# Graph-network kernel: sums stored at their block's place, a pipelined projection, and first loads issued in the sorting phase

**Trace summary.** How to read it: one execution, slowest core, us unless ns; L and a number is a source line. 1 busy time by engine, 2 the same in 40 slices (tenths; PEclk the granted TensorE clock), 3 DMA queues, 4 the chain that set the end, 5 groups by cost and what they waited for, 6 DMA issues and landing times. The chain is left out here.

```text
span 9889.2 us, 169619 instructions
## 1 busy us (share of the span) xinstructions
PE 6787.5 (69%) x35186; PEld 4696.2 (47%) x35186; DVE 7751.8 (78%) x22195; ACT 4776.4 (48%) x9303; POOL 6421.5 (65%) x5433
## 2 busy tenths in 40 slices
PE   2776638888748888857888871354465446899996
PEld 1554425555435555435555541221122222899996
DVE  7776649999849999948999973398889888566664
ACT  0221127777727777737888861222232223344442
POOL 0777756666637666636666646298889866566664
PEclk9999999999969999969999985677788678555555
DMA  3111126666756666756666685764556454332234
GB/s 100 25 26 25 26 63 164 164 163 162 144 75 163 163 164 163 152 79 160 173 177 174 175 126 187 274 211 174 193 179 213 170 191 147 62 59 59 58 59 38
DMA packets 1664726, 1305.76 MB, mean 132 GB/s; under 512 B 1393011, under 2 KB 1462851, under 8 KB 1639939
## 3 DMA queue, kind: packets, MB, share of 16 engines
q1 hardware_dynamic: 1459266, 1025.41, 34.0%
q0 software_dynamic: 173568, 269.81, 16.7%
q10 hardware_dynamic: 31680, 8.12, 0.4%
HBM read 767.45 MB, written 535.24 MB: 132 GB/s over the span
## 5 line engine op out<-in xcount | busy, mean ns | idle before, releaser
L1080 POOL DMA_INDIRECT got<-table_conv,rec x2880 | 2771.0, 962 | 1469.0 <-issue 1201.0
L1401 POOL DMA_INDIRECT edges_by_src<-held_meta,held_place x782 | 1819.3, 2326 | 547.0 <-DMA held_place<-held_slots 310.7
L1101 PE MATMUL ps_count<-hot_src,hot 128*128 128x500 f16 (+1 forms) x6720 | 1622.4, 372 | 427.8 <-DVE snap L1222 421.9
L704 POOL DMA_INDIRECT got<-table_heads,rec x880 | 876.0, 995 | 548.3 <-DMA rec<-edges_by_src 294.1
L1185 ACT ACTIVATE hot_src<-distance,ones 128x1500 f16<-128x1500 f32 (+1 forms) x720 | 1173.0, 1629 | 24.6
L333 POOL DMA_INDIRECT edges_by_dst<-send,slots x782 | 857.2, 1096 | 480.7 <-DVE send L514 242.9
L1101 PEld LDWEIGHTS ps_count<-hot_src,hot 128*128 128x128 f16 x6720 | 639.2, 109 | 981.5 <-issue 650.4
L1567 PE MATMUL ps_dense<-dense_tiles,table_nodes 128*65 128x512 f32 (+1 forms) x2100 | 848.9, 557 | 252.2 <-DVE dense_tiles L1659 252.2
L1204 DVE TENSOR_SCALAR hot_src<-column,rec 128x1000 f16<-128x1000 f16 (+3 forms) x2160 | 1009.8, 474 | 0.0
L1222 DVE TENSOR_TENSOR snap<-snap,ps_count 128x1000 f32<-128x1000 f32 (+1 forms) x720 | 904.1, 1256 | 111.1 <-DMA edge_totals<-snap 110.4
L1178 ACT ACTIVATE distance<-column,rec 128x1000 f32<-128x1000 f16 (+1 forms) x720 | 848.2, 1178 | 0.0
(11 more groups left out here) (274 smaller groups left out, 15965.4 us busy)
## 6 DMA issues: line engine op xcount, KB each, us to landing
edge_totals<-snap SPq DMA_DIRECT2D x480, 500.0 KB
dense_tiles<-edge_counts SPq DMA_DIRECT2D x150, 1600.0 KB
edge_totals<-snap SPq DMA_DIRECT2D x240, 600.0 KB
dense_tiles<-edges_absent SPq DMA_DIRECT2D x150, 800.0 KB
attr<-edges_by_dst SPq DMA_DIRECT2D x720, 64.0 KB
got<-table_conv,rec POOLq DMA_INDIRECT x2880
edge_counts<-dense_tiles SPq DMA_DIRECT2D x25, 1600.0 KB
dense_tiles<-edge_totals SPq DMA_DIRECT2D x12, 3200.0 KB
```

Of the source, the lines that this page charges most:

```text
L704: pool.indirect_dma_start(got[:, slot, t, :], None, table, bass.IndirectOffsetOnAxis(ap=rec[:, slot, t, 0:1].bitcast(I32), axis=0),).then_ ...
L1080: pool.indirect_dma_start(got[:, slot, t, :], None, table, bass.IndirectOffsetOnAxis(ap=rec[:, slot, t, 0:1].bitcast(I32), axis=0),).then_ ...
L1101: m = pe.matmul(ps_count[:, n, 0:size], hot16[:, sl, :], hot_src[:, sl % 2, t, at:at + size], start=t == 0, stop=t == G - 1)
L1401: pool.indirect_dma_start(self.table, bass.IndirectOffsetOnAxis(ap=self.place[0:part, c:c + 1], axis=0), self.meta[0:part, c, :], None).th ...
```

**Starting point.**

| | before |
|---|---|
| device time, median of 3 runs | 9874.79 us (9862.11 to 9880.99) |
| the profiled execution's own time | 9890.97 us |
| its span | 9889.2 us |
| VectorE busy | 7751.8 us (78%) |
| TensorE busy | 6787.5 us (69%) |
| GpSimd busy | 6421.5 us (65%) |
| ScalarE busy | 4776.4 us (48%) |
| mean granted TensorE clock | 0.842 of full speed |

**Computes.**

```python
q, k, v = x @ Wq + bq, x @ Wk + bk, x @ Wv + bv     # per head
e = edge_attr @ We
kj = k[src] + e
alpha = jnp.sum(q[dst] * kj, axis=-1) / jnp.sqrt(C)
m = segment_max(alpha, dst)
a = jnp.exp(alpha - m[dst])
a = a / (segment_sum(a, dst) + 1e-16)
out = segment_sum(a[..., None] * (v[src] + e), dst)
out = out + x @ Ws + bs                              # then PReLU
```

**Modification.**

- The loads of weights and `x` move out of the first phase into `sort_edges`, where ScalarE's queue issues them; the 50 loads of `x` become four, and only the last block of `x` is zeroed before.
- `project` reads the blocks of `x` directly, turns them in chunks of four blocks, and goes over sets of as many blocks as fill one PSUM bank, with two banks for the turned blocks and four for the products. GpSimd sets the row of ones. The tables go out in two halves.
- `attend_rows` stores each group's sums at its block's place in DRAM, each store after the one before has landed, and brings all blocks back in one transfer at the end of its phase; the 25 gathers and their phase are gone.

```diff
+def first_loads(st, w):
 ...
+    full = (NB - 1) * P
+    for at in (0, D):
+        loads.append((st.x[:, 0:NB - 1, at:at + D], w["x"][0:full, :].rearrange("(b p) c -> p b c", p=P)))
+        loads.append((st.x[0:LAST, NB - 1, at:at + D], w["x"][full:N, :]))
+    return loads
 ...
 def build_constants(nc, st, w):
-            dve.memset(st.x[:, :, :], 0.0).then_inc(zeroed, 1)
+            dve.memset(st.x[:, NB - 1, :], 0.0).then_inc(patterns, 1)
 ...
-        @block.sync
-        def _(sp):
-            sp.wait_ge(zeroed, 2)
-            for dst, src in loads:
-                sp.dma_start(dst, src).then_inc(weights_in, 16)
-            sp.wait_ge(weights_in, 16 * len(loads))
 ...
 def sort_edges(...):
             @block.scalar
             def _(act):
+                loads = first_loads(st, w)
+                for to, come_from in loads:
+                    act.dma_start(to, come_from).then_inc(weights_in, 16)
                 for c in range(EC):
                     act.wait_ge(lo_turned, c + 1)
 ...
+                act.wait_ge(weights_in, 16 * len(loads))
 ...
-def project(nc, st, weights, k_rows, parts, table, q_table, sh, logits=None):
+def project(nc, st, weights, parts, table, q_table, sh):
+    per = 512 // width
+    sets = [range(at, min(at + per, NB)) for at in range(0, NB, per)]
+    TURN, BANKS = 2, 4
+    half = len(sets) // 2
 ...
+            @block.gpsimd
+            def _(pool):
+                pool.memset(xt[D:D + 1, :], 1.0).then_inc(ones_ready, 1)
 
             @block.tensor
             def _(pe):
-                with pe.Fori(0, NB // U) as i:
-                    wait_apart(pe, x_ready, i + 1, carrier)
-                    for u in range(U):
-                        t = pe.transpose(ps_t[0:tr, u, :], xs[:, u, :], st.ident[:, :])
-                    t.then_inc(turned, 1)
-                    pe.wait_ge(xt_ready, i + 1)
-                    for u in range(U):
-                        m = pe.matmul(ps_y[:, u, 0:width], xt[0:k_rows, u, :], weights, start=True, stop=True)
+                def turn(c):
+                    if c >= TURN:
+                        pe.wait_ge(xt_ready, c - TURN + 1)
+                    for k in range(CHUNKS[c][1] // P):
+                        m = pe.transpose(ps_t[0:D, c % TURN, k * P:(k + 1) * P], st.x[:, 4 * c + k, 0:D], st.ident[:, :])
+                    m.then_inc(turned, 1)
+
+                turn(0)
+                turn(1)
+                done = 2
+                pe.wait_ge(ones_ready, 1)
+                for i, blocks in enumerate(sets):
+                    needed = blocks[-1] // 4 + 1
+                    pe.wait_ge(xt_ready, needed)
+                    if i >= BANKS:
+                        pe.wait_ge(stored, len(parts) * (i - BANKS + 1))
+                    for j, b in enumerate(blocks):
+                        m = pe.matmul(ps_y[:, i % BANKS, j * width:(j + 1) * width], xt[0:D + 1, b * P:(b + 1) * P], weights,
+                                      start=True, stop=True)
                     m.then_inc(multiplied, 1)
+                    while done < min(needed + TURN, len(CHUNKS)):
+                        turn(done)
+                        done += 1
 ...
             @block.sync
             def _(sp):
                 if table is not None:
-                    sp.wait_ge(rows_ready, 1)
-                    sp.dma_start(table.rearrange("(b p) w -> p b w", p=P), st.table[:, :, 0:sh.row]).then_inc(table_out, 16)
 ...
+                    middle = sets[half][0]
+                    for sets_done, blocks in ((half, slice(0, middle)), (len(sets), slice(middle, NB))):
+                        sp.wait_ge(stored, len(parts) * sets_done)
+                        sp.dma_start(rows[:, blocks, :], st.table[:, blocks, 0:sh.row]).then_inc(table_out, 16)
+                        sp.dma_start(q_rows[:, blocks, :], st.q[:, blocks, 0:qw]).then_inc(table_out, 16)
+                    sp.wait_ge(table_out, 64)
 ...
 def attend_rows(...):
                         wait_apart(sp, s["merged"], g + 1, s["carrier"])
-                        sp.dma_start(at_group(out, g).rearrange("g p w -> (g p) w"), sums[:, sl, :]).then_inc(kept[sl], 16)
+                        b = graph.block_of(sp, g)
+                        if past(g, 1):
+                            wait_apart(sp, s["sums_kept"], 16 * g, s["carrier"])
+                        sp.dma_start(held_sums[bass.ds(b, 1), :, :].rearrange("b p w -> (b p) w"), sums[:, sl, :]
+                                     ).then_inc(s["sums_kept"], 16)
                         wait_apart(sp, s["snapped"], g + 2, s["carrier"])
                         if past(g, 1):
                             wait_apart(sp, s["counts_kept"], 16 * g, s["carrier"])
-                        b = graph.block_of(sp, g)
 ...
                 pipeline(sp, body, LAG)
-                for k in range(RING):
-                    sp.wait_ge(kept[k], 16 * (groups // RING))
+                sp.wait_ge(s["sums_kept"], 16 * groups)
+                sp.dma_start(st.acc[:, :, 0:VW], held_sums.rearrange("b p w -> p b w")).then_inc(s["collected"], 16)
                 sp.wait_ge(s["counts_kept"], 16 * groups)
+                sp.wait_ge(s["collected"], 16)
 ...
                         if past(g, RING):
-                            dve.wait_ge(kept[three], landed(g - RING, three, 16))
+                            dve.wait_ge(s["sums_kept"], 16 * g - 16 * (RING - 1))
 ...
-        with phase(nc, "nothing") as (block, _sems):
-            @block.gpsimd
-            def _(pool):
-                for b in range(NB):
-                    pool.indirect_dma_start(st.acc[:, b, 0:VW], None, history,
-                                            bass.IndirectOffsetOnAxis(ap=graph.last_rows[:, b:b + 1], axis=0)
-                                            ).then_inc(collected, 16)
-                pool.wait_ge(collected, 16 * NB * (calls + 1))
```

More of the change, by code:

```diff
@@ L143, in block_of @@
         return self.read(eng, self.blocks, g, NB - 1)
-def build_constants(nc, st, w):
[L148 to L172, removed]
-        for b in range(NB):
-            n = P if b < NB - 1 else LAST
-            loads.append((st.x[0:n, b, 0:D], w["x"][b * P:b * P + n, :]))
-            loads.append((st.x[0:n, b, D:2 * D], w["x"][b * P:b * P + n, :]))
@@ new lines, in first_loads @@
+def first_loads(st, w):
+    loads = []
+    for l in range(3):
+        heads = 1 if l == 2 else 2
+        for i, name in enumerate(("v", "k", "q", "s")):
+            loads.append((st.w_conv[0:D, l, i * D:(i + 1) * D], w[f"L0_gnn_W{name}{l}"]))
+            loads.append((st.w_conv[D:D + 1, l, i * D:(i + 1) * D], w[f"L0_gnn_b{name}{l}"].unsqueeze(0)))
+        for j in range(G):
+            loads.append((st.w_edge[j * DE:(j + 1) * DE, l, j * D:(j + 1) * D], w[f"L0_gnn_We{l}"]))
+    for i, name in enumerate(("v", "k", "q")):
+        loads.append((st.w_heads[0:D, i * D:(i + 1) * D], w[f"L3_gnn_W{name}"]))
+        loads.append((st.w_heads[D:D + 1, i * D:(i + 1) * D], w[f"L3_gnn_b{name}"].unsqueeze(0)))
+    loads.append((st.w_out[0:D, :], w["L3_gnn_Wo"]))
+    loads.append((st.w_out[D:D + 1, :], w["L3_gnn_bo"].unsqueeze(0)))
+    loads.append((st.w_std[0:D, :], w["L1_gnn_W_std"]))
+    loads.append((st.w_gat2[0:D, :], w["L2_gnn_W"]))
+    loads.append((st.w_skip[D:2 * D, :], w["L1_gnn_W_skip"][0:D, :]))
+    loads.append((st.w_skip[0:D, :], w["L1_gnn_W_skip"][D:2 * D, :]))
+    for i, name in enumerate(("L1_gnn_a_src_std", "L1_gnn_a_dst_std", "L1_gnn_a_src_skip",
+                              "L1_gnn_a_dst_skip", "L1_gnn_b_std", "L1_gnn_b_skip")):
+        loads.append((st.rows[:, i, :], w[name].partition_broadcast(P)))
+    for i in range(2):
+        loads.append((st.rows[:, 6 + i, :], w["L2_gnn_a"][i * D:(i + 1) * D].partition_broadcast(P)))
+    loads.append((st.prelu[:, :], w["L0_gnn_prelu_a"].partition_broadcast(P)))
+    full = (NB - 1) * P
[3 more added lines that the diff above has]
+    return loads
@@ L178, in _ @@
+def build_constants(nc, st, w):
+    with phase(nc, "patterns") as (block, (patterns,)):
         @block.gpsimd
@@ L184, in _ @@
         def _(dve):
-            dve.memset(st.w_edge[:, :, :], 0.0).then_inc(zeroed, 1)
-            dve.memset(st.x[:, :, :], 0.0).then_inc(zeroed, 1)
-            dve.wait_ge(patterns, 2)
+            dve.memset(st.w_edge[:, :, :], 0.0).then_inc(patterns, 1)
+            dve.memset(st.x[:, NB - 1, :], 0.0).then_inc(patterns, 1)
+            dve.wait_ge(patterns, 4)
             dve.tensor_copy(st.iota[:, :], st.iota_i[:, :]).then_inc(patterns, 1)
             dve.tensor_copy(st.part[:, :], st.part_i[:, :]).then_inc(patterns, 1)
-            dve.wait_ge(patterns, 4)
+            dve.wait_ge(patterns, 6)
             dve.tensor_scalar(st.ident[:, :], st.iota[:, 0:P], st.part[:, 0:1], None, ALU.is_equal).then_inc(patterns, 1)
@@ L194, in _ @@
             dve.memset(st.ones[:, :], 1.0).then_inc(patterns, 1)
-            dve.memset(st.xt[D:D + 1, :, :], 1.0).then_inc(patterns, 1)
```

(76 more changed lines are left out.)

**Outcome.** The edit saved 2.9% of the run time.

The changed kernel took 9598.78 us (median of 4 runs, 9569.12 to 9620.48) beside 9877.89 us (median of 4, 9862.11 to 9887.07) of the kernel before: a ratio of 0.9714, 95% interval 0.9697 to 0.973, or 279 us less. The profiled executions have spans of 9618.6 and 9889.2 us, 270.6 us apart.

| stretch | before, us | after, us | saved, us |
|---|---|---|---|
| start to the first instruction of the sorting phase | 60.2 | 3.9 | 56.3 |
| sorting | 1288.7 | 1289.1 | -0.4 |
| last sum of a layer to the node update, three layers | 43.6 + 43.5 + 43.7 | 9.6 + 9.5 + 10.0 | 101.7 |
| stretch that holds the projection, three layers | 61.7 + 67.5 + 67.5 | 38.3 + 44.1 + 44.1 | 70.2 |
| the same for the heads, and for the output | 58.7 + 73.5 | 33.0 + 62.9 | 36.3 |

What follows compares the result with a forecast made beforehand. The prediction took three places where one engine works and the rest wait as the path: 53 + 87 + 70 + 12 = 222 us off 9875, about 9650 us; with a little for the clock, 9645 us, range 9595 to 9695.

Steps and rivals of the forecast that it cites:

- The start: Before sorting: loads issued from ScalarE leave the path on which sorting waits for the queue issuing them; about 53 us saved.
- The collection: End of each layer's attention: one transfer of 25 blocks replaces 25 gathers; about 29 us in each of three layers, 87 us.
- The projection: Five projections: a pipeline leaves TensorE's own time plus some 3 us; 14 us saved in each, 70 us.
- The halved store: Projection's table store: half of the table goes out beneath the pipeline; 3 us for each of four tables, 12 us.
- More from a better clock in the denser work: Projections: should TensorE's clock rise in the denser work, more would come; no separate size given.
- No cost from the added wait in the group loop: Group loop: the store of sums waits for the one before, sent a whole group earlier; no cost expected.
- The other side of the forecast: Group loop: added wait and earlier block read make SyncE set the pace, 475 us, about 10,125 us; slower by over 0.2%: 0.03.
- The small allowance for a better clock: Whole-kernel time: a little for TensorE's clock, taking the forecast from about 9650 us to 9645 us.

**Why the prediction was right, and where its sum was off.**

The prediction said 9645 us, 9595 to 9695; measured were 9598.78, in the range but at its edge (two of the four executions lay below it), with 279 us saved where the forecast had 230. The main cause of the outcome is what was forecast: three stretches in which one engine worked or issued while the others waited are gone from the path. By the two traces they are 264.5 of the 270.6 us between the spans, where the sum of the forecast had 222, and each comes back when its part alone is undone. That the time stayed in the range owes something to its width: all three terms were too small.

- **The start: 53 us forecast, 56.3 measured.** Sorting begins at 3.9 us in place of 60.2, and runs as long as before (1289 us). With the loads alone put back into the constants phase the kernel took 9655.91 us, 57 more. It was slightly under-sized: the constants are done at 2.9 us and not 6.8, as the zeroing of the whole of `x` (2.73 us) and the row of ones (0.59 us) left that phase; from there to the first instruction of sorting 1.0 us remains.
- **The collection: 29 us a layer forecast, 34 measured.** The mechanism was right: 25 gathers issued one after the other gave way to one transfer. The step that was off is the size given to what remains. Of the 40 us between the last store of a layer's totals and its node update, 11 were to stay, and 8.1 did. Another 2 us lay ahead of that store: the last totals go out 1.5 us after the last sum and not 3.5. The block number is now read before the sums are stored and no longer between the two stores; that this is the reason is not shown, as no run changed it alone. With the gathers and their history alone put back, the kernel took 9718.84 us, and the three ends, each from a layer's last sum to its node update, took 97.8 us more.
- **The projection: 70 + 12 us forecast, 106.5 measured.** This is the largest miss, and again one of size. A pipeline was to leave TensorE's own time, 29.4 us, and 3 us to fill it, so 14 us less in each of the five projections. In the three layers it left 28.7 us from the first transpose to the last table store where there were 46.7, so 18.0 came. The 29.4 us were added up from groups that ran apart; in the pipeline the end of one group overlaps the start of the next, and the same 75 instructions keep TensorE busy 27.2 us, with one wait of 0.89 us. The heads' projection, read the same way, gave 18.8. The output's gave 9.7: its groups were only 5 x (1.25 + 2.39) = 18.2 us of the 30.6 from its first transpose to the next phase, so the same working gives 9.4 there and not 14; the 14 us of one layer had been taken for all five. The halved store gave 4.6 us a projection, not 3; with the tables stored at once again the stretches were 4.5 to 4.6 us longer. The front, where a copy of `x` fell away, gave 0.8 us in four projections and 2.4 in the heads', which the sum did not have. With the old projection alone put back, the kernel took 9737.46 us, and the five stretches that hold one took 107 us more.
- **More from a better clock in the denser work: not so in the projection.** In the second layer's TensorE was busy 27.2 of 29 us, and the granted clock stayed at 0.50, that is 1.2 GHz, as it did in the third layer's, the heads' and the output's. For the first layer's projection the trace has no entry of the clock yet, but its last 14 matmuls took the same 6.18 us.
- **No cost from the added wait in the group loop: no cost that can be told from the spread.** The three loops took 4322.5 us after and 4309.4 before; 13 us over 720 groups would be 0.02 us a group, and in the runs of the other kernels the sum lay between 4313 and 4323, the old loop with 4315.9 among them. The reason given was only half right: the store before has not always landed. In the first layer's loop SyncE waited 27.2 us for stores of sums, which it never did before; but it waited 63.1 us for stores of totals in place of 90.4, so both together are the same. The other side of the forecast, a SyncE queue that sets the pace for 475 us more, did not come.

What the sum did not have is the attention of the last network: 22 us of the profiled difference. The small allowance for a better clock was made for the projections, so a better clock elsewhere is nothing that it foresaw. That phase is bound by TensorE, busy 97% of it, and its length goes with the clock that is granted: before and after the change, length times clock is 789 and 790 us (0.582 and 0.592 in the traces' records of the clock). Over eight kernels with the same 7040 matmuls there it took 1286 to 1357 us:

| kernel | last attention, us | granted clock |
|---|---|---|
| before | 1356.9 | 0.58 |
| only the old projection back | 1356.2 | 0.58 |
| only the gathers back | 1345.2 | 0.59 |
| only the heads' projection back | 1344.4 | 0.60 |
| changed kernel | 1334.7 | 0.59 |
| only the loads back | 1326.1 | 0.60 |
| tables in one store | 1321.9 | 0.60 |
| 122.8 us of delay added | 1286.0 | 0.63 |

It does not follow the time at which the phase begins: the delayed kernel began it late and had the shortest. Nor does the run that changed only the projection in front of it speak for a better clock behind denser work: with the heads' projection put back the clock was no lower than in the changed kernel, and the phase was 9.7 us longer because TensorE stood idle 48.3 us of it in place of 36.3. The other two kernels with the old projection there have the lowest clock of all, so this is not settled; it is one profile each.

The executions of the changed kernel alone differ by 51 us, and that is the clock too: at mean clocks of 0.848 to 0.853, span times clock is 8157 to 8165 us in all four. The profiled one is the slowest of them. Profile against profile, undoing the collection costs 98.9 us, of which its stretches have 97.8, and undoing the projection 121.6, of which its stretches have 107 and the last attention 21.5. In the medians of whole runs it is 120 and 139 us. What lies beyond the stretches may be this clock by chance, or a little of it belongs to the change; no run here parts the two.

**What to carry to other kernels.**

Look for stretches between phases in which one engine issues or computes and the rest sit at a barrier: their whole length is on the path, and each can be priced from the timeline and checked by undoing it alone. When short groups of instructions are turned into a pipeline, the sum of their busy times can overstate the engine's own work, since the ends of the groups overlap the next starts: here 29.4 us became 27.2. Read this for each shape by itself: a saving taken from one projection and used for all five was 4 us too small for four of them and 4 us too large for the output's. Where a long phase is bound by TensorE at a clock that varies, read small terms from their own stretch of the trace and not from the total.

**What the runs showed of the hardware.**

A phase in which TensorE has hardly an idle moment, the last attention of the changed kernel, ran mostly at half clock. Two windows of 10 us in it (length; busy time and instructions of PE, PEld, DVE, ACT and POOL; granted clock; share and GB/s of the DMA engines):

```profile
8285.00:8295.00 10.00, 10.00 (x48) 10.00 (x49) 5.48 (x18) 3.78 (x11) 6.52 (x7) 0.50 0.24 53
8295.00:8305.00 10.00, 9.45 (x72) 9.10 (x71) 8.68 (x28) 5.83 (x16) 6.76 (x7) 0.84 0.34 65
```

In the first TensorE is busy all of the 10 us at 0.50 of the clock and gets 48 matmuls done; in the second the clock rises to 1.00 at 8296.4 us, and 72 are done. Timeline rows of the same work on either side:

```profile
8291.19 1.80 PE L784 MATMUL ps_max<-group_max,hot_t 128*128 128x1 f32 x8
8292.85 1.95 PE L740 MATMUL ps_q<-node_q,hot_t 128*128 128x64 f32 x8
...
8297.20 1.00 PE L784 MATMUL ps_max<-group_max,hot_t 128*128 128x1 f32 x8
8298.06 1.08 PE L740 MATMUL ps_q<-node_q,hot_t 128*128 128x64 f32 x8
```

Nothing that TensorE did changed between them: the same groups came back to back on both sides, and it had not been idle before the clock rose. The Trainium skill, TensorE: Matmul & The Clock Gate, What's actually happening, says that "the default state is throttled, and activity releases the throttle"; by that rule the phase would be released throughout, and this trace does not agree, with 0.59 on average at 97% busy. What releases it here is open.

One transfer in place of 25 gathers: the Trainium skill, DMA: Bandwidth & Descriptors, Anatomy of one DMA, gives a transfer issued from GpSimd a fixed cost of about 2.0 us. The gathers agree, landing 2.3 to 2.6 us after issue; but what they cost here was their issue in a row, 1.25 us from one to the next, 25 times.
